# Last chunk's pair products: one sample per matmul in two banks, instead of two samples per matmul in three

**Profile.** The page is one execution under the profiler, slowest core; times in us unless marked ns, Lnnn a source line. Parts: engine busy times, 40 slices in busy tenths (PEclk is TensorE's granted clock), DMA queues, the critical chain, the costliest instruction groups (busy, mean ns, idle before and its releaser), DMA issues.

```text
span 106.9 us, 3699 instructions
## 1 busy us (share of the span) xinstructions
PE 97.7 (91%) x1554; PEld 86.8 (81%) x1554; DVE 75.2 (70%) x197; ACT 55.4 (52%) x154; POOL 67.2 (63%) x75
## 2 busy tenths in 40 slices
PE   3998999999999499999999889999993699999993
PEld 3865888888888399999889679899881699999991
DVE  2199999999997999953573696373169788281732
ACT  4143827957944930400973695331166997181731
POOL 2787777777777777777777777777777774000000
DMA  1999998966971279322222222222211322000000
GB/s 21 247 257 268 235 248 227 270 155 167 235 143 49 52 224 411 112 61 63 55 55 58 59 55 64 71 54 51 55 55 49 78 60 67 8 0 6 0 0 0
DMA packets 4872, 11.62 MB, mean 109 GB/s; under 512 B 2100, under 2 KB 2236, under 8 KB 4728
## 3 DMA queue, kind: packets, MB, share of 16 engines
q1 hardware_dynamic: 2680, 6.93, 23.5%
q0 software_dynamic: 2176, 4.46, 17.2%
HBM read 11.24 MB, written 0.00 MB: 105 GB/s over the span
## 4 chain that ended last, share of the span: by engine, by line
POOL 53%; PE 19%; issue 17%; DMA 5%; ACT 2%; POOLq 1%; DVE 0%
POOL rows L435 53%; PE acc L596 5%; PE wide L586 4%; PE acc L634 3%; DMA rows<-in_tbl_dram,idx 3%; ACT pairs L287 2%; DMA idx<-in_ids_dram 2%; PE wide L570 2%; PE tp L596 2%; POOLq L125 1%; PE tp L519 1%; PE acc L642 1%; PE tp L532 1%; ACT embT L275 0%; PE tp L570 0%
## 5 line engine op out<-in xcount | busy, mean ns | idle before, releaser
L435 POOL DMA_INDIRECT rows<-in_tbl_dram,idx x68 | 66.4, 977 | 21.8 <-issue 20.1
L459 PE MATMUL acc<-onehot,high 125*128 125x512 f32 x48 | 18.2, 399 | 0.6 <-ACT high L903 0.4
L459 PE MATMUL acc<-onehot,low 125*128 125x512 f32 x48 | 17.3, 390 | 0.0
L506 PE MATMUL acc<-onehot,high 125*128 125x256 f32 x64 | 16.7, 297 | 0.0
L747 DVE TENSOR_SCALAR onehot<-wanted,rownum 125x1024 fp32r<-125x1024 f32 x24 | 16.4, 750 | 0.0
L287 DVE COPY pairs<-wide 26x64 f32<-26x64 f32 (+2 forms) x52 | 11.0, 211 | 7.7 <-PE wide L551 4.6
L506 PE MATMUL acc<-onehot,low 125*128 125x256 f32 x64 | 15.7, 283 | 0.0
L903 ACT CAST high<-table 125x1024 fp32r<-125x1024 f32 x10 | 10.3, 1049 | 9.1 <-PE acc L459 7.2
L596 PE MATMUL acc<-pairs,w_sb 128*128 128x128 f32 x112 | 14.0, 278 | 0.4 <-ACT embT L922 0.4
L596 PEld LDWEIGHTS acc<-pairs,w_sb 128*128 128x128 f32 x112 | 13.0, 192 | 0.6 <-issue 0.5
L764 DVE TENSOR_TENSOR low<-table,high 125x512 fp32r<-125x512 f32 x20 | 12.6, 686 | 0.8 <-ACT high L903 0.8
(11 more groups left out here) (61 smaller groups left out, 110.0 us busy)
## 6 DMA issues: line engine op xcount, KB each, us to landing
table<-in_tbl_dram SPq DMA_DIRECT2D x10, 448.0 KB
rows<-in_tbl_dram,idx POOLq DMA_INDIRECT x68, 4.3
w_sb<-in_w_dram SPq DMA_DIRECT2D x1, 1024.0 KB, 4.6
table<-in_tbl_dram SPq DMA_DIRECT2D x10, 52.0 KB
w_sb<-in_w_dram SPq DMA_DIRECT2D x1, 512.0 KB, 5.9
pairs<-in_dense_dram SPq DMA_DIRECT2D x4, 8.0 KB
pairs<-stage SPq DMA_DIRECT2D x4, 8.0 KB
pairs<-stage SPq DMA_DIRECT2D x4, 10.5 KB
```

Source lines behind the costliest of these rows:

```text
L435: pool.indirect_dma_start(row(c, t), None, gathered[t - K], bass.IndirectOffsetOnAxis(ap=idx[:, c, t - K:t - K + 1].bitcast(U32), axis=0), ...
L459: return nc.tensor.matmul(acc[:, pick_bank(p, t), :], part[:, p % 2, t, k, :], onehot[:, (HOT[p] + k) % HOTBUFS, t, :], start=start, stop= ...
L506: last = nc.tensor.matmul(acc[:, pick_bank(p, t), cols], part[:, p % 2, t, k, :], onehot[:, (HOT[p] + k) % HOTBUFS, t, cols], start=(k == ...
```

**Old kernel.**

| | before |
|---|---|
| time, median of 3 | 109.89 us |
| time of the profiled execution | 108.75 us |
| its span | 106.9 us |
| TensorE matmul, busy | 97.7 us (91%) |
| VectorE, busy | 75.2 us (70%) |
| ScalarE, busy | 55.4 us (52%) |
| GpSimd, busy | 67.2 us (63%) |
| GpSimd's share of the chain that ended last | 53% |

**Reference program.**

```python
e = jnp.stack([tbl_0[ids[:, 0]], ..., tbl_26[ids[:, 26]]], axis=1)   # (512, 27, 128)
interactions = jnp.einsum('bnd,bmd->bnm', e, e)                       # 27 x 27 per sample
i, j = jnp.triu_indices(27, k=1)
z = interactions[:, i, j]                                             # (512, 351)
h = jnp.concatenate([z, dense_ctx], axis=1)                           # (512, 367)
h = jnp.maximum(h @ W_top1 + b_top1, 0.0)                             # (512, 512)
h = jnp.maximum(h @ W_top2 + b_top2, 0.0)                             # (512, 256)
return h @ W_top3                                                     # (512, 1)
```

**Patch.**

- The early part of the last chunk goes through `gram`, one sample in a matmul (18 weight columns, 18 moving columns) in the four strips, in two regions in two banks; the third bank is no longer used, and copies go from 15 to 10 an engine and per two strips.
- The late part takes one sample in a matmul as well: 128 matmuls of 26 weight and 8 moving columns for 64 of 64 and 16.
- Two memsets on VectorE that padded `embT` for the two-sample form are gone, with their waits.
- VectorE and ScalarE copy all of the early part before the first-layer blocks of chunk 2, where a third of it stood after `end_out`.
- The second region of chunk 2 is copied to `pairs` by 8 copies an engine instead of 12. Four of them now stand before the signal that starts the DMAs of `move(2)`, where none did; the other four stand where the twelve stood.

```diff
-    PER_BANK = BANK // (2 * (LATE - 1))
-    EARLY_PARTS = [(a, min(a + PER_BANK, BLOCKS)) for a in range(0, BLOCKS, PER_BANK)]
...
-        def parted_out(copy, c, h, strips):
+        def some_quadrants(copy, c, h, strips, quadrants):
             for s in strips:
-                found = products(h, F - 1)[QUAD * s:QUAD * s + F - 1]
-                columns_out(copy, c, h, s, found[:, :, LOW:F - 1], slice(0, TILES), (0, QUADS - 1))
-                columns_out(copy, c, h, s, found[0:MOVED, :, LOW:F - 1], slice(0, TILES - 1), range(1, QUADS - 1))
-                last = columns_out(copy, c, h, s, found[:, :, LOW + QUADS * (TILES - 1):F - 1],
-                                   slice(TILES - 1, TILES), range(1, QUADS - 1))
+                last = columns_out(copy, c, h, s, products(h, F - 1)[QUAD * s:QUAD * s + F - 1, :, LOW:F - 1],
+                                   slice(0, TILES), quadrants)
             return last
...
-        def early_out(copy, part, strips):
+        def early_out(copy, h, strips):
             for s in strips:
-                found = early_products(part, s, LATE - 1)
-                for j in range(QUADS):
-                    last = copy(pairs[QUAD * j:QUAD * j + LATE - 1, LASTC, 0:TILES - LATE_TILES, early_samples(part, s)],
-                                found[:, :, LOW + j:LATE - 1:QUADS].rearrange("p g r -> p r g"))
+                last = columns_out(copy, LASTC, h, s, products(h, LATE - 1)[QUAD * s:QUAD * s + LATE - 1, :, LOW:LATE - 1],
+                                   slice(0, TILES - LATE_TILES))
             return last
...
             def gram(c, h, part):
...
-                columns = F - 1
-                groups = NG * (c + 1)
+                columns = F - 1 if c < LASTC else LATE - 1
+                groups = NG * (c + 1) if c < LASTC else EARLY_GROUPS
...
             def late_gram(part):
                 if part == 0:
-                    pe.wait_ge(s_padded, 2)
...
                 for g in range(part * (BLOCKS // 2), (part + 1) * (BLOCKS // 2)):
-                    for u in range(QUADS // 2):
-                        last = nc.tensor.matmul(wide[2 * QUAD * u:2 * QUAD * (u + 1), 0,
-                                                     g * 2 * LATE_COLUMNS:(g + 1) * 2 * LATE_COLUMNS],
-                                                two_samples(u, g, 0, QUAD).rearrange("d o t -> d (o t)"),
-                                                two_samples(u, g, LATE, F), start=True, stop=True)
+                    for s in range(QUADS):
+                        last = nc.tensor.matmul(wide[QUAD * s:QUAD * s + F - 1, 0, g * LATE_COLUMNS:(g + 1) * LATE_COLUMNS],
+                                                of_sample(LASTC, s, g, 0, F - 1),
+                                                of_sample(LASTC, s, g, LATE, F), start=True, stop=True)
...
-            early_gram(0)
-            early_gram(1)
-            early_gram(2)
+            gram(LASTC, 0, 0)
+            gram(LASTC, 0, 1)
+            gram(LASTC, 1, 0)
+            gram(LASTC, 1, 1)
             layer1(2, h1_order(2)[0:2])
...
             def staged(c, h):
                 dve.wait_ge(s_gram, c * REGIONS + h + 1)
                 for s in (0, 1):
-                    last = stage_out(nc.vector.tensor_copy, c, h, s, F - 1)
-                last.then_inc(s_stage[0], 1)
+                    stage_out(nc.vector.tensor_copy, c, h, s, F - 1)
+                some_quadrants(nc.vector.tensor_copy, c, h, (0, 1), range(1, QUADS - 1)).then_inc(s_stage[0], 1)
 
             def parted(c, h):
-                parted_out(nc.vector.tensor_copy, c, h, (0, 1)).then_inc(s_pairs[0], 1)
+                some_quadrants(nc.vector.tensor_copy, c, h, (0, 1), (0, QUADS - 1)).then_inc(s_pairs[0], 1)
...
-            nc.vector.memset(embT[:, LASTC * P:B, F:QUAD], 0.0).then_inc(s_padded, 1)
-            nc.vector.memset(embT[:, LASTC * P:B, LATE:F], 0.0).then_inc(s_padded, 1)
...
             early_stage(0)
             early_columns(0)
             early_stage(1)
-            early_stage(2)
-            early_columns(2)
+            early_columns(1)
             h1_blocks(2, h1_order(2)[0:2])
             transposed(18)
             h1_blocks(2, h1_order(2)[2:4])
             dve.wait_ge(s_tp, END + 1)
             end_out(nc.vector.tensor_copy, 0).then_inc(s_embend[0], 1)
-            early_columns(1)
             h2_block(2)
             late_part()
```

More of the change, by code:

```diff
@@ L116, in dlrm_tower @@
     HALF = TGROUP // 2
-    PER_BANK = BANK // (2 * (LATE - 1))
-    EARLY_PARTS = [(a, min(a + PER_BANK, BLOCKS)) for a in range(0, BLOCKS, PER_BANK)]
-    assert len(EARLY_PARTS) == 3
+    assert REGION * (LATE - 1) <= BANK
     WHILE_PICKING = (1, 3, 5, 6, 7)
@@ L122, in dlrm_tower @@
     assert GROUP_STARTS[NG] == F and LATE in GROUP_STARTS and GROUP_STARTS[NG - 1] == F - TGROUP
-    assert BLOCKS * 2 * LATE_COLUMNS <= BANK
+    assert BLOCKS * LATE_COLUMNS <= BANK
     with ExitStack() as ctx:
@@ L182, in dlrm_tower @@
         s_cleared = sem("s_cleared")
-        s_padded = sem("s_padded")
         s_idsf = sem("s_idsf")
@@ L315, in pairs_out @@
             return last
[L317 to L336, removed]
-        def early_out(copy, part, strips):
+        def early_out(copy, h, strips):
             for s in strips:
-                found = early_products(part, s, LATE - 1)
-                for j in range(QUADS):
-                    last = copy(pairs[QUAD * j:QUAD * j + LATE - 1, LASTC, 0:TILES - LATE_TILES, early_samples(part, s)],
-                                found[:, :, LOW + j:LATE - 1:QUADS].rearrange("p g r -> p r g"))
-            return last
-        def two_samples(u, g, a, b):
-            b0 = LASTC * P + 2 * (u * BLOCKS + g)
-            return embT[:, b0:b0 + 2, a:b]
+                last = columns_out(copy, LASTC, h, s, products(h, LATE - 1)[QUAD * s:QUAD * s + LATE - 1, :, LOW:LATE - 1],
+                                   slice(0, TILES - LATE_TILES))
+            return last
         def late_out(copy, tiles, quadrants, strips):
@@ L355, in late_out @@
             count = F - 1 if r1 == TILES else MOVED
-            found = wide[:, 0, 0:BLOCKS * 2 * LATE_COLUMNS].rearrange("p (g u n) -> p g u n", u=2, n=LATE_COLUMNS)
+            found = wide[:, 0, 0:BLOCKS * LATE_COLUMNS].rearrange("p (g n) -> p g n", n=LATE_COLUMNS)
             for s in strips:
-                b0 = s // 2 * 2 * BLOCKS + s % 2
                 for j in quadrants:
                     n = QUADS * (r0 - TILES + LATE_TILES) + j
-                    last = copy(pairs[QUAD * j:QUAD * j + count, LASTC, r0:r1, b0:b0 + 2 * BLOCKS - 1:2],
-                                found[QUAD * s:QUAD * s + count, :, s % 2, n:n + QUADS * (r1 - r0 - 1) + 1:QUADS]
+                    last = copy(pairs[QUAD * j:QUAD * j + count, LASTC, r0:r1, s * BLOCKS:(s + 1) * BLOCKS],
+                                found[QUAD * s:QUAD * s + count, :, n:n + QUADS * (r1 - r0 - 1) + 1:QUADS]
                                 .rearrange("p g r -> p r g"))
@@ L528, in last_transposes @@
                         pe.wait_ge(s_emb[bank], (END + 1 - bank) // 2)
-                        if bank == 1:
-                            for e in range(2):
-                                pe.wait_ge(s_pairs[e], REGIONS * LASTC + 2)
                     last = nc.tensor.transpose(tp[:, bank, n % HALF, :], row(LASTC, F - TGROUP + n),
@@ L555, in gram @@
                     last.then_inc(s_gram, 1)
[L557 to L561, removed]
-                    pe.wait_ge(s_padded, 2)
[L563 to L568, removed]
-                    for u in range(QUADS // 2):
-                        last = nc.tensor.matmul(early_bank(part)[2 * QUAD * u:2 * QUAD * (u + 1),
-                                                                 (g - g0) * columns:(g - g0 + 1) * columns],
-                                                two_samples(u, g, 0, QUAD).rearrange("d o t -> d (o t)"),
-                                                two_samples(u, g, 1, LATE), start=True, stop=True)
-                last.then_inc(s_gram, 1)
             def late_gram(part):
                 if part == 0:
-                    pe.wait_ge(s_padded, 2)
                     for e in range(2):
@@ L726, in _ @@
             for e in range(2):
-                pe.wait_ge(s_pairs[e], REGIONS * LASTC + len(EARLY_PARTS))
+                pe.wait_ge(s_pairs[e], REGIONS * CHUNKS)
             for o in h1_order(LASTC):
@@ L792, in early_stage @@
                 for s in (0, 1):
-                    last = early_stage_out(nc.vector.tensor_copy, part, s)
-                if part == len(EARLY_PARTS) - 1:
+                    last = stage_out(nc.vector.tensor_copy, LASTC, part, s, LATE - 1)
+                if part == REGIONS - 1:
                     last.then_inc(s_stage[0], 1)
@@ L938, in staged @@
                 for s in (2, 3):
-                    last = stage_out(nc.scalar.copy, c, h, s, F - 1)
-                last.then_inc(s_stage[1], 1)
```

(8 more changed lines are left out.)

**Predicted.** The prediction took the gathers to bound the kernel up to 93 us, then the serial tail from the last transposes on. Only the late part's gain counted: 109.89 - 0.8 = 109.1 us, range 107.8 to 110.3 us.

**After the run.** The edit cost 3.2% of the run time.

The kernel takes 112.64 us (median of 5, 112.08 to 114.5) against 109.11 us before (median of 5): ratio 1.032, interval 1.027 to 1.037. The profiled execution took 112.75 us, its span is 110.9 us, 4.0 us more than before.

What follows compares the result with a forecast made beforehand.

Steps and rivals of the forecast that it cites:

- 256 single-sample records take 2.9 to 3.8 us, as chunk 2's do, in the late part 3.1 us: Early and late parts: 256 records each at chunk 2's pace; late part 3.1 us instead of 3.91, a gain of 0.8 us.
- TensorE reaches the last transposes earlier and waits longer for the last gather, so the early part costs or gives nothing: Early part, ahead of the last transposes: TensorE arrives 1 to 2 us earlier and waits on untouched gathers, gaining nothing.
- The later DMAs of chunk 2 and its fewer copies are off the path: Chunk 2 ahead of the last transposes: its later move, like the memsets, changes nothing, since the gathers set the end there.
- The copies behind the late part keep their time: Copies following the late part's products: number and size unchanged, so they stay at 2.50 us.
- The strongest other way: Late part: doubled instructions held up at issue, 1.2 us per 64 records instead of 0.8; 4.8 us, kernel 110.8 us.

**Why the prediction was wrong.**

Main cause: TensorE waited for its own code. One sample per matmul doubles the instructions of the last chunk's products, 512 more, two more 16 KB packets, and they are used up faster than they were fetched. In the changed kernel TensorE stood still for 0.89 us in the early part and for 2.10 us in the late part, behind instructions 2753 and 3521, three times 256 apart, and went on 1.38 and 1.39 us after a packet had landed. Ten filler products (20 records) ahead of both parts moved both holes forward by just 20 records. In an execution with them the clock was 2.4 GHz throughout, and it still took 111.67 us, where the changed kernel took 112.75 us and the kernel before 108.75 us.

- *256 single-sample records take 2.9 to 3.8 us, as chunk 2's do, in the late part 3.1 us.* This is the step that failed. It took the pace of 64 records and stretched it to 256 in a row, where the wait for code came in: from its first record to the layer behind it the early part took 5.74 us and the late part 4.5 us. Chunk 2's records stand in groups of 64 with other work between them; that this leaves the fetch its time is likely but not shown, as one late hole of 2.26 us stayed with a layer moved in between the halves. In a row the late part's records were faster than forecast, 233 in 2.10 us, and then there was nothing to run. The late part took 0.7 us more instead of 0.8 us less. With the late part alone in single samples the hole was 2.69 us and the kernel 1.8% slower.
- *TensorE reaches the last transposes earlier and waits longer for the last gather, so the early part costs or gives nothing.* Wrong: they started at 96.29 us, 3.2 us later than before, with no wait for the gather. The early part began 0.6 us later, most of it a wait for an earlier gather (82.53 us and not 82.05 us), and, from its first record to the layer behind it, took 5.74 us where it had taken 4.65 us. The 16 first-layer records behind it took 3.76 us where they had taken 2.05 us, at 1.2 GHz and not 2.4.
- *The clock* did not come into the forecast. In the changed kernel it fell at 83.2 us, in the idle time ahead of the early part, so the short matmuls did not lower it. What it costs overlaps with the waits for code: at full clock the early hole grew from 0.89 to 1.21 us, and one more of 0.49 us came behind it. (The late hole lay at full clock in both.) The clock is a share of the loss in the change as it ran, 1.7 us in the 16 records behind the early part alone, but at full clock 2.9 of the 4.0 us stayed.
- *The later DMAs of chunk 2 and its fewer copies are off the path.* Right: the eight copies for chunk 2's second region, put alone on the kernel before, gave a ratio of 0.994 (0.987 to 1.001). The memsets were not tried by themselves.
- *The copies behind the late part keep their time.* Right, 2.49 us against 2.50 us.
- *The strongest other way: instructions held up at issue, the late part at 4.8 us, the kernel at 110.8 us.* It was right in kind, and the late part came near, at 4.5 us to the next layer. But it was priced as a slower pace in the late part alone. The same wait in the early part, and the clock, moved the point where the gather used to decide.

The Trainium skill, page "Runtime: NRT & Kernel Launch", section "Instruction fetch mechanics", says that code is refilled in blocks of 16 KiB, 256 instructions; the 14 packets against 12 and the holes' distances agree. The same section of the Trainium skill calls the cost of crossing a block's boundary "mostly hidden". Where 256 short records stand in a row the measurement differs, with up to 2.69 us in the open, and it decides.

**What to carry to other kernels.**

Count instructions, not only their durations: a form that halves the work per matmul and doubles the matmuls can lose all of it to code fetches, and a pace read from short groups with long matmuls between them doesn't hold for hundreds of short ones in a row. An idle stretch put down to "issue", in the middle of a loop that waits for nothing, is to be laid beside the instruction queue's DMA packets; if the hole moves by as many records as are added far ahead of it, that points to a wait for code. Here a small sign stood in the trace of the kernel before: a pause of 0.23 us in chunk 2's weight loads, 1.34 us behind a packet. A slack of 0.23 us at a wait, as TensorE had for the last gather, does not keep a stage off the path when that stage can grow by 3 us.

**What the runs showed of the hardware.**

- In nine holes of six kernels work resumed 1.34 to 1.51 us after a 16 KB code packet had landed, and the packet itself took 0.9 to 1.6 us. In the late parts in single samples the fetch started within 0.12 us of the last record before the main hole, so nearly all of this was waited for; in the early parts it started 0.9 to 1.9 us ahead of it. In three of these late parts it started 1.0 us after TensorE had stepped into the page before (the change: 98.68 us, then 99.67 us), so the next page was usable 3.3 to 3.9 us after that step, while the 128 records of a page ran in 1.1 us. What starts a fetch stays open: with layers moved in between the short matmuls, it began 4.0 us after TensorE had gone past instruction 3009, and only when the code had run out.
- The clock fell after idle time of TensorE, but not after every idle stretch: with the late part alone it fell at 98.1 us, at the end of a hole of 2.69 us; with the fillers it stayed full behind holes of 1.21 and 2.62 us. With the late part alone put back to two samples it fell at 85.1 us, amid the short records of the early part, 0.7 us behind the end of a hole of 0.44 us.
